# Who turns the gathered rows: VectorE's 32x32 blocks or TensorE's transposes, for four of the 28 expert visits of a mixture-of-experts kernel

## The chip, the core and the metric

The kernel runs on one core of a Trainium2 chip. Its time is the device time of one execution, in microseconds (us), median of three runs. The profile is of one further execution. The engines are called as the profile calls them: PE is TensorE (matmul; PEld is its weight load), DVE is VectorE, ACT is ScalarE, POOL is GpSimd and SP is SyncE.

## The reference, cut to what matters

```python
x = x + jnp.tanh(g_xattn[0]) * _L0_xattn_ref(ctx_1024, ctx_1024, _layernorm(x, axis=-1), ...)
x = x + jnp.tanh(g_ffn[0]) * _L0_ffn_ref(_layernorm(x, axis=-1), ...)
...
    # in _L0_ffn_ref: E = 16 experts, D = 256, DFF = 1024
    gates, idx = jax.lax.top_k(affinity, CAP)                    # after six Sinkhorn rounds
    expert_in = jnp.take_along_axis(x[:, None, :, :], idx[..., None], axis=2)
    h = jax.nn.gelu(jnp.einsum('becd,edf->becf', expert_in, w1) + b1[None, :, None, :])
    expert_out = jnp.einsum('becf,efd->becd', h, w2) + b2[None, :, None, :]
    out = out.at[jnp.arange(b)[:, None, None], idx].add(gates[..., None] * expert_out)
```

The change is in the last part, where each expert gathers its rows of x, puts them through two matrix products with a GELU between, and adds the result back into the output rows. Everything is float32; the products are split into a rounded part (`_hi`) and its remainder (`_lo`), three matmuls for one.

## The kernel before

Attention and routing come first (`attention_and_routing`, up to about 420 us of the span). In its last stretch the hidden products of the first half (h = 0) of experts 0 to 3 are already made and kept in `stash`. Then `experts` runs. Its work is a list of steps, `ORDER`; step q is (e, h, m): expert e, half h of its 1024 gathered rows (512 rows, HS), and m one of eight chunks of 128 hidden channels. Steps 0 to 51 are the mixed part, in which steps of h = 0 of experts 1 to 3, which take their hidden values from `stash`, alternate with steps of h = 1, which make theirs. From step 52 on every step makes its own hidden values. A step that does is here called a full step, the other kind a stash step. In the mixed part from step 4 on the even steps are full, the odd ones stash steps.

For a full step PE runs `hidden_step(q)`, six matmuls of 128x512 into `ex_hidden_ps`; ACT applies GELU (`hidden`) and rounds it (`h_hi`); DVE subtracts (`h_lo`); and PE, two steps later, runs `out_step(q)`, twelve matmuls of 128x256 into `out_ps` (h = 1) or `first_bank` (h = 0). For a stash step the first six matmuls are missing. Each engine works through its own list in order, and semaphores join them.

A visit is one (e, h) whose hidden values are made in this part: (0,1), (1,1), (2,1), (3,1), (4,0), (4,1) and so on, numbered from 0. The rows of visit n are gathered by POOL (`fetch_rows(n)`, four indirect DMAs) at step m = 0 of visit n-2. They have to be turned, so that the channels lie on the partitions: `turn_blocks` has DVE turn them in 16 pieces (`xT`, STREAM_TRANSPOSE), spread over the steps of the visit before. Then ACT rounds them (`round_x`, `ex_x_hi`, twice, k = 0 and 1), DVE subtracts (`split_x_lo`, `ex_x_lo`, twice), and the first hidden step of visit n waits for that (`x_done`). The rows of visit 0 and those of the stashed halves are turned by PE already, in the attention part (line 935, into `score_ps`).

Beside this, at steps listed in `SPLITS`, ACT rounds a chunk of the next expert's weights (`w_hi`) and POOL subtracts (`split_w_lo`, `w_lo`, line 1668). `SCALES` says at which steps ACT scales the finished rows of a half (`o_rows`), `ADDS` at which step POOL adds them into the output with four indirect DMAs (`add_rows`, line 1687), and `BIASED` where DVE adds b2 (`o_sum`). For the first four experts `scale_positions` puts the two scalings of a half at the first steps, from four after its last step on, that neither `SPLITS` nor `TURNS` has taken, and the adding one step after the second scaling, or eight after the last step, whichever is later. On POOL's list at one step the order is: fetch, `w_lo`, add. On PE's list a step is: hidden step q, out step q-2.

## Time and profile before

| | us |
|---|---|
| time, median of 3 runs (lowest, highest) | 1125.41 (1124.38, 1126.08) |
| time of the profiled execution | 1123.89 |
| its span | 1122.1 |
| PE busy in the span | 1067.2 (95%) |
| DVE busy | 791.1 (71%) |
| ACT busy | 705.7 (63%) |
| POOL busy | 681.0 (61%) |

The span is what the profiler saw from the first instruction to the last; the time of the same execution is 1.8 us more. Busy shares are means over parts that are bound by different things, so they only say that PE is the engine with the least room. What the change is worth has to be read where PE waits.

### The profile page before, as it was taken

How to read it: one execution, taken by the hardware profiler on the slowest of the kernel's cores; microseconds unless marked ns; L12 is line 12 of the kernel's file. 1: busy time of each engine (PE TensorE's matmuls, PEld its weight loads, DVE VectorE, ACT ScalarE, POOL GpSimd, SP SyncE). 2: the span in 40 equal slices, each digit the busy share in tenths (PEclk: the TensorE clock that was granted, in tenths of full speed). 3: DMA queues.
4: the chain of work that ended last, by engine and by line, in shares of the span. 5: the costliest groups of instructions: out<-in, count | busy, mean ns of one | idle time of the engine just before them, and what ended most of it. 6: DMA issues, size and time to landing. Idle time of an engine off the chain costs nothing.

```text
span 1122.1 us, 23991 instructions
## 1 busy us (share of the span) xinstructions
PE 1067.2 (95%) x9008; PEld 927.0 (83%) x9008; DVE 791.1 (71%) x1481; ACT 705.7 (63%) x1303; POOL 681.0 (61%) x665
## 2 busy tenths in 40 slices
PE   8999999999989878988999999999999999999996
PEld 7778788877777667887889989898898988998995
DVE  5556656578655658777788778877888778887852
ACT  3565666666524656776766666666666676666663
POOL 3234444433354854766867676777677777777654
PEclk9999999999989999999999999999999999999999
DMA  3122222212353322444535444444444444444333
GB/s 94 33 81 83 82 79 81 77 49 63 97 148 100 112 76 85 99 82 104 99 88 108 94 98 99 96 93 95 108 91 90 95 104 95 90 98 99 85 39 38
DMA packets 110322, 98.93 MB, mean 88 GB/s; under 512 B 12800, under 2 KB 104064, under 8 KB 110208
## 3 DMA queue, kind: packets, MB, share of 16 engines
q1 hardware_dynamic: 85632, 63.82, 19.2%
q0 software_dynamic: 24576, 33.57, 18.2%
q8 instruction: 73, 1.20, 0.4%
q14 instruction: 41, 0.34, 0.1%
HBM read 71.92 MB, written 25.43 MB: 87 GB/s over the span
## 4 chain that ended last, share of the span: by engine, by line
PE 34%; POOL 11%; issue 10%; DVE 4%; ACT 3%; POOLq 0%; ACTq 0%; DVEq 0%
PE ex_hidden_ps L1811 16%; PE first_bank L1819 9%; PE out_ps L1819 8%; POOL out_x L1687 5%; POOL x_rows L1676 3%; DVE h_lo L1782 3%; POOL w_lo L1668 3%; ACT hidden L1728 1%; DVE xT L1765 1%; ACT o_rows L1719 1%; ACT h_hi L1736 1%; ACT w_hi L1708 0%; DVE ex_x_lo L1753 0%; DVE o_sum L1775 0%; POOLq L1608 0%
## 5 line engine op out<-in xcount | busy, mean ns | idle before, releaser
L1782 DVE TENSOR_TENSOR h_lo<-hidden,h_hi 128x512 fp32r<-128x512 f32 x248 | 241.6, 976 | 146.0 <-ACT h_hi L1736 141.8
L1728 ACT ACTIVATE hidden<-ex_hidden_ps,consts 128x512 f32<-128x512 f32 x224 | 154.1, 688 | 193.3 <-PE ex_hidden_ps L1811 169.9
L1687 POOL DMA_INDIRECT out_x<-o_rows,slot_row x128 | 219.0, 1711 | 52.3 <-issue 33.3
L1668 POOL TENSOR_TENSOR w_lo<-w_in,w_hi 128x512 fp32r<-128x512 f32 x120 | 164.2, 1417 | 120.0 <-ACT w_hi L1708 117.6
L1765 DVE STREAM_TRANSPOSE xT<-x_rows 32x256 f32<-32x256 f32 x432 | 188.4, 436 | 15.1
L1811 PE MATMUL ex_hidden_ps<-ex_x_hi,w_hi 128*128 128x512 f32 x448 | 178.6, 399 | 2.6 <-POOL w_lo L1668 1.4
L1811 PE MATMUL ex_hidden_ps<-ex_x_lo,w_hi 128*128 128x512 f32 x448 | 177.4, 396 | 0.0
L1811 PE MATMUL ex_hidden_ps<-ex_x_hi,w_lo 128*128 128x512 f32 x448 | 174.7, 390 | 0.0
L1736 ACT ACTIVATE h_hi<-hidden 128x512 fp32r<-128x512 f32 x248 | 157.0, 633 | 23.1 <-ACT hidden L1728 0.8
L1819 PE MATMUL out_ps<-w_hi,h_hi 128*128 128x256 f32 x512 | 145.9, 285 | 15.4 <-DVE h_lo L1782 15.4
L1819 PE MATMUL out_ps<-w_hi,h_lo 128*128 128x256 f32 x512 | 145.5, 284 | 0.0
L1819 PE MATMUL out_ps<-w_lo,h_hi 128*128 128x256 f32 x512 | 145.3, 284 | 0.0
L1819 PE MATMUL first_bank<-w_hi,h_hi 128*128 128x256 f32 x480 | 136.3, 284 | 0.5 <-DVE h_lo L1782 0.4
L1819 PE MATMUL first_bank<-w_hi,h_lo 128*128 128x256 f32 x480 | 136.2, 284 | 0.0
L1819 PE MATMUL first_bank<-w_lo,h_hi 128*128 128x256 f32 x480 | 136.1, 284 | 0.0
L1676 POOL DMA_INDIRECT x_rows<-x_scratch,slot_row x104 | 114.0, 1096 | 34.7 <-issue 30.9
L1226 DVE TENSOR_REDUCE neg_max<-first_bank 128x4 f32<-128x480 f32 x128 | 77.7, 649 | 70.7 <-PE first_bank L866 70.7
L1819 PEld LDWEIGHTS out_ps<-w_hi,h_hi 128*128 128x128 f32 x512 | 98.1, 192 | 24.3 <-DVE h_lo L1782 19.2
L663 ACT ACTIVATE probT<-score_ps 120x512 f32<-120x512 f32 x128 | 69.5, 595 | 54.1 <-PE score_ps L882 54.1
L1819 PEld LDWEIGHTS out_ps<-w_lo,h_hi 128*128 128x128 f32 x512 | 98.3, 192 | 4.5
L1811 PEld LDWEIGHTS ex_hidden_ps<-ex_x_hi,w_lo 128*128 128x128 f32 x448 | 84.5, 189 | 19.4
L1819 PEld LDWEIGHTS out_ps<-w_hi,h_lo 128*128 128x128 f32 x512 | 98.3, 192 | 0.0
(215 smaller groups left out, 2333.7 us busy)
## 6 DMA issues: line engine op xcount, KB each, us to landing
w_in<-in_w SPq DMA_DIRECT2D x272, 128.0 KB, 2.3
recip_rows<-slot_index_scratch SPq DMA_DIRECT2D x64, 128.0 KB, 2.7
x_in<-in_x SPq DMA_DIRECT2D x16, 256.0 KB, 2.8
x_scratch<-x SPq DMA_DIRECT2D x32, 128.0 KB, 1.7
out_x<-x_out SPq DMA_DIRECT2D x16, 256.0 KB, 2.4
x_rows<-x_scratch,slot_row POOLq DMA_INDIRECT x128, 2.8
recip_rows<-in_w SPq DMA_DIRECT2D x16, 128.0 KB, 2.3
b<-in_b SPq DMA_DIRECT2D x16, 128.0 KB, 3.2
```

Of the source, the lines that this page charges most:

```text
L663: act.activation(probT[h][:, j, :], score_ps[i][0:KC, :], ACT.Exp, scale=SCALE).then_inc(exp_done, 1)
L1226: dve.tensor_reduce(neg_max[t][:, j, :], max_ps[i][:, 0:G * KC].rearrange("p (g k) -> p g k", k=KC), AX, ALU.max, negate=True).then_inc(ma ...
L1668: pool.tensor_tensor(w_lo[e % 2][:, m, :], w_in[m % W_RING][:, :], w_hi[e % 2][:, m, :].bitcast(F32), ALU.subtract).then_inc(w_done, 1)
L1676: pool.indirect_dma_start(out=x_rows[n % 2][t][:, :], out_offset=None, in_=keep["x2_rows"], in_offset=bass.IndirectOffsetOnAxis(ap=slot_ro ...
L1687: pool.indirect_dma_start(out=dram["out"], out_offset=bass.IndirectOffsetOnAxis(ap=slot_row[:, e, TS * h + t:TS * h + t + 1], axis=0), in_ ...
L1719: act.activation(o_rows[h][t][:, :], o_sum[h][:, t * D:t * D + D], ACT.Copy, scale=consts[:, e, M + TS * h + t:M + TS * h + t + 1]).then_i ...
L1728: act.activation(hidden[q % 2][:, :], hidden_ps[f % 2][:, :], ACT.Gelu_apprx_tanh, bias=consts[:, e, m:m + 1]).then_inc(gelu_done, 1)
L1736: act.activation(h_hi[q % 4][:, :], hidden[q % 2][:, :], ACT.Copy).then_inc(h_hi_done, 1)
L1765: dve.transpose(dst[j, :, :, i], src[i, :, :, j]).then_inc(x_turned, 1)
L1782: dve.tensor_tensor(h_lo[q % 4][:, :], hidden[q % 2][:, :], h_hi[q % 4][:, :].bitcast(F32), ALU.subtract).then_inc(h_done, 1)
L1811: ins = pe.matmul(hidden_ps[f % 2][:, :], w[e % 2][:, m, d * P:d * P + P], x[n % 2][:, d, :], start=(i == 0), stop=(i == 3 * KD - 1))
L1819: ins = pe.matmul(out_ps[h][t // 2][:, (t % 2) * D:(t % 2) * D + D], x[q % 4][:, t * P:t * P + P], w[e % 2][:, m, D:2 * D], start=(m == 0 ...
```

## The change

For the visits 1 to 4 (`BY_TENSOR = RAW = 4`; the second to the fifth), PE turns the rows in place of DVE: `turn_rows(n, k)` makes four transposes against the identity into a PSUM bank of its own (`xT_ps[k]`), after PE's out step at the steps in `TURNS`. These are now steps m = 1 (k = 0) and m = 3 (k = 1) of the visit before; until now ACT's `round_x` stood at m = 3 and m = 4 (m = 4 and 5 for visit 1). ACT and DVE read the turned rows of these visits from PSUM. The visits from 5 on are turned as before. Since `scale_positions` looks at `TURNS`, the scalings and addings of the first experts move too.

```diff
+BY_TENSOR = RAW
...
         for k in range(KD):
-            rounds[at[first_round + k]] = (n + 1, k)
-        done = 0
-        for q, share in shares:
-            blocks[q] = (n + 1, range(done, done + share))
-            done += share
+            rounds[at[2 * k + 1 if n + 1 <= BY_TENSOR else 3 + k]] = (n + 1, k)
+        if n + 1 > BY_TENSOR:
+            before, done = [AT[(*VISITS[n - 1], m)] for m in range(M)], 0
+            for q, share in ((before[5], 2), (before[6], 3), (before[7], 3), (at[0], 3), (at[1], 3), (at[2], 2)):
+                blocks[q] = (n + 1, range(done, done + share))
+                done += share
...
+        xT_ps = [bank(f"ex_xT_ps{k}") for k in range(KD)]
...
+        def turned(n, k):
+
+            if n <= BY_TENSOR:
+                return x_turned, KD * (n - 1) + k + 1
+            return blocks_turned, 4 * 4 * (n - BY_TENSOR)
+
+        def turned_rows(n, k):
+            return xT_ps[k][:, :] if n <= BY_TENSOR else xT[:, k, :]
...
-                act.wait_ge(x_turned, 4 * 4 * n)
-                act.activation(x_hi[n % 2][:, k, :], xT[:, k, :], ACT.Copy).then_inc(x_hi_done, 1)
+                act.wait_ge(*turned(n, k))
+                act.activation(x_hi[n % 2][:, k, :], turned_rows(n, k), ACT.Copy).then_inc(x_hi_done, 1)
...
-                dve.tensor_tensor(x_lo[n % 2][:, k, :], xT[:, k, :], x_hi[n % 2][:, k, :].bitcast(F32), ALU.subtract
+                dve.tensor_tensor(x_lo[n % 2][:, k, :], turned_rows(n, k), x_hi[n % 2][:, k, :].bitcast(F32), ALU.subtract
...
+            def turn_rows(n, k):
+                if k == 0:
+                    pe.wait_ge(rows_in[n % 2], 64 * (n // 2 + 1))
+                if n >= 2:
+                    pe.wait_ge(x_done, KD * (n - 2) + k + 1)
+                for t in range(TS):
+                    ins = pe.transpose(xT_ps[k][:, t * P:t * P + P], x_rows[n % 2][t][:, k * P:k * P + P], ident[:, :])
+                ins.then_inc(x_turned, 1)
...
                 if 2 <= q < len(ORDER) - HELD + 2:
                     out_step(q - 2)
+                if q in TURNS and TURNS[q][0] <= BY_TENSOR:
+                    turn_rows(*TURNS[q])
```

The first place is DVE at the start of `experts`, steps 0 to 3. Before, four blocks of visit 1 stand behind each of the four `h_lo`:

```order
L1782 TENSOR_TENSOR h_lo_7521<-hidden_7515,h_hi_7517 128x512
L1765 STREAM_TRANSPOSE xT<-x_rows_65 32x4x2x32 x4
L1782 TENSOR_TENSOR h_lo_7522<-hidden_7516,h_hi_7518 128x512
L1775 TENSOR_TENSOR o_sum_7528<-first_bank,b_7526 128x512 x2
L1765 STREAM_TRANSPOSE xT<-x_rows_65 32x4x2x32 x4
L1782 TENSOR_TENSOR h_lo_7523<-hidden_7515,h_hi_7519 128x512
L1765 STREAM_TRANSPOSE xT<-x_rows_65 32x4x2x32 x4
L1782 TENSOR_TENSOR h_lo_7524<-hidden_7516,h_hi_7520 128x512
L1765 STREAM_TRANSPOSE xT<-x_rows_65 32x4x2x32 x4
```

The same place in the changed kernel:

```order
L1786 TENSOR_TENSOR h_lo_7521<-hidden_7515,h_hi_7517 128x512
L1786 TENSOR_TENSOR h_lo_7522<-hidden_7516,h_hi_7518 128x512
L1779 TENSOR_TENSOR o_sum_7528<-first_bank,b_7526 128x512 x2
L1786 TENSOR_TENSOR h_lo_7523<-hidden_7515,h_hi_7519 128x512
L1758 TENSOR_TENSOR ex_x_lo_69<-ex_xT_ps,ex_x_hi_67 128x512
L1786 TENSOR_TENSOR h_lo_7524<-hidden_7516,h_hi_7520 128x512
```

All blocks are gone, and the first of the two `ex_x_lo` now stands among these steps, with its first input in PSUM.

The second place is PE in the same steps, where in the changed kernel four transposes stand between the hidden steps 1 and 2 (they stand at seven more places, each behind an out step; before there is nothing at these places):

```order
L1824 MATMUL ex_hidden_ps<-ex_x_hi_66,w_hi_72 128x512
L1824 MATMUL ex_hidden_ps<-ex_x_lo_68,w_hi_72 128x512
L1824 MATMUL ex_hidden_ps<-ex_x_hi_66,w_lo_73 128x512
L1810 MATMUL ex_xT_ps<-ident,x_rows_65 128x128 x4
L1824 MATMUL ex_hidden_ps<-ex_x_hi_66,w_hi_72 128x512
L1824 MATMUL ex_hidden_ps<-ex_x_lo_68,w_hi_72 128x512
```

The third place is POOL around the fetch of visit 4, in expert 2's turn (steps 27 to 37); `out_x` are the addings, `x_rows` the fetch, `w_lo` the weight splits. Before:

```order
L1687 DMA out_x<-o_rows_7533,slot_row 4096x256
L1676 DMA x_rows_64<-x_scratch,slot_row 128x256 x4
L1668 TENSOR_TENSOR w_lo_71<-w_in_56,w_hi_70 128x512
L1668 TENSOR_TENSOR w_lo_71<-w_in_57,w_hi_70 128x512
L1668 TENSOR_TENSOR w_lo_71<-w_in_58,w_hi_70 128x512
L1687 DMA out_x<-o_rows_7534,slot_row 4096x256
L1687 DMA out_x<-o_rows_7535,slot_row 4096x256
```

In the changed kernel:

```order
L1692 DMA out_x<-o_rows_7533,slot_row 4096x256
L1681 DMA x_rows_64<-x_scratch,slot_row 128x256 x4
L1673 TENSOR_TENSOR w_lo_71<-w_in_56,w_hi_70 128x512
L1673 TENSOR_TENSOR w_lo_71<-w_in_57,w_hi_70 128x512
L1673 TENSOR_TENSOR w_lo_71<-w_in_58,w_hi_70 128x512
L1673 TENSOR_TENSOR w_lo_71<-w_in_59,w_hi_70 128x512
L1673 TENSOR_TENSOR w_lo_71<-w_in_56,w_hi_70 128x512
L1692 DMA out_x<-o_rows_7534,slot_row 4096x256
L1692 DMA out_x<-o_rows_7535,slot_row 4096x256
```

Two weight splits now stand ahead of the adding that before came directly behind the third: the adding of (1,1) has moved from step 34 to 37. In the same way that of (0,1) moves from 18 to 21 and that of (2,1) from 50 to 53, while that of (0,0) moves forward, from 11 to 7, and so no longer stands directly ahead of the fetch at step 12. The addings of (1,0) at 27 and of (2,0) at 43 stay directly ahead of the fetches at 28 and 44.

## Rows read from the trace of the kernel before

**Rows 1.** Busy time by stretch: opening, mixed part, its end, later steps

```profile
core 0: us, PE busy (x) PEld busy (x) DVE busy (x) ACT busy (x) POOL busy (x), PEclk, DMA share, GB/s
420.30:443.08 22.78, 19.28 (x108) 16.78 (x109) 17.76 (x25) 12.56 (x22) 10.60 (x9) 0.93 0.27 81
443.08:553.48 110.40, 100.22 (x681) 92.09 (x680) 82.71 (x112) 83.45 (x146) 76.02 (x55) 0.98 0.45 97
...
431.40:434.80 3.40, 3.40 (x14) 2.92 (x13) 3.18 (x8) 0.99 (x2) 1.27 (x1) 0.50 0.39 122
...
523.60:526.90 3.30, 3.30 (x18) 3.30 (x17) 3.17 (x6) 3.16 (x6) 0.00 (x0) 0.50 0.23 71
...
600.00:1100.00 500.00, 498.57 (x3170) 451.46 (x3169) 388.18 (x600) 337.03 (x569) 360.09 (x255) 1.00 0.44 91
```

**Rows 2.** Waits of PE from 300 to 560 us, the longest

```profile
PE out_ps L1819 <- DVE h_lo L1782: 13.1, 7, 3.0
```

**Rows 3.** PE's timeline: the longer of these waits, in brackets

```profile
430.54 0.39 PE L1819 MATMUL out_ps<-w_hi,h_hi 128*128 128x256 f32 x1 [3.02 <-DVE h_lo L1782]
...
471.95 0.38 PE L1819 MATMUL out_ps<-w_hi,h_hi 128*128 128x256 f32 x1 [1.11 <-DVE h_lo L1782]
...
483.58 0.39 PE L1819 MATMUL out_ps<-w_hi,h_hi 128*128 128x256 f32 x1 [2.86 <-DVE h_lo L1782]
...
511.16 0.39 PE L1819 MATMUL out_ps<-w_hi,h_hi 128*128 128x256 f32 x1 [1.48 <-DVE h_lo L1782]
```

**Rows 4.** The chain that ended last: undisturbed steps, a restart, hidden step 22

```profile
447.50 1.39 PE ex_hidden_ps L1811 x6
448.89 1.43 PE out_ps L1819 x12
...
471.95 1.69 PE out_ps L1819 x12
...
475.08 1.40 PE ex_hidden_ps L1811 x6
```

**Rows 5.** DVE's timeline (start, us, line, operation)

```profile
424.02 1.83 DVE L1765 STREAM_TRANSPOSE xT<-x_rows 32x256 f32<-32x256 f32 x4
425.88 4.61 DVE L1782 TENSOR_TENSOR h_lo<-hidden,h_hi 128x512 fp32r<-128x512 f32 x1
...
478.01 5.52 DVE L1782 TENSOR_TENSOR h_lo<-hidden,h_hi 128x512 fp32r<-128x512 f32 x1 [0.29 <-ACT h_hi L1736]
```

**Rows 6.** POOL's timeline (an x3 row is three back to back)

```profile
426.19 3.73 POOL L1668 TENSOR_TENSOR w_lo<-w_in,w_hi 128x512 fp32r<-128x512 f32 x3
...
477.67 1.56 POOL L1687 DMA_INDIRECT out_x<-o_rows,slot_row  x1 [0.30 <-issue]
478.66 4.31 POOL L1668 TENSOR_TENSOR w_lo<-w_in,w_hi 128x512 fp32r<-128x512 f32 x3
...
506.77 3.77 POOL L1668 TENSOR_TENSOR w_lo<-w_in,w_hi 128x512 fp32r<-128x512 f32 x3
```

**Rows 7.** ACT's timeline: in the opening, and around step 34

```profile
424.50 0.63 ACT L1736 ACTIVATE h_hi<-hidden 128x512 fp32r<-128x512 f32 x1
...
438.79 0.64 ACT L1712 ACTIVATE ex_x_hi<-xT 128x512 fp32r<-128x512 f32 x1 [2.10 <-DVE xT L1765]
...
508.69 0.62 ACT L1708 ACTIVATE w_hi<-w_in 128x512 fp32r<-128x512 f32 x1
```

**Rows 8.** PE's timeline: a group of four transposes before experts begins

```profile
414.00 0.66 PE L935 MATMUL score_ps<-ident,x_rows 128*128 128x128 f32 x4 [0.58 <-DMA x_rows<-x_scratch,slot_row]
414.41 0.36 PE L1093 MATMUL first_bank<-w_hi,w_hi 128*128 128x256 f32 x1
```

**Rows 9.** Instructions by line: min/median/max ns, whole execution

```profile
L935 PE MATMUL score_ps<-ident,x_rows x40: 272/273/447, 330.2 to 416.5; 128*128 128x128 f32 x40
L1401 DVE TENSOR_TENSOR ex_x_lo<-score_ps,ex_x_hi x10: 690/692/692, 331.9 to 417.4; 128x512 fp32r<-128x512 f32 x10
L1753 DVE TENSOR_TENSOR ex_x_lo<-xT,ex_x_hi x54: 677/686/3993, 441.4 to 1081.0; 128x512 fp32r<-128x512 f32 x54
```

More of the change, by code:

```diff
@@ L1557, in turn_positions @@
         at = [AT[e, h, m] for m in range(M)]
-        if n == 0:
-            shares, first_round = ((at[0], 4), (at[1], 4), (at[2], 4), (at[3], 4)), 4
-        else:
-            before = [AT[(*VISITS[n - 1], m)] for m in range(M)]
-            shares = ((before[5], 2 if n > 1 else 0), (before[6], 3), (before[7], 3), (at[0], 3 if n > 1 else 4),
-                      (at[1], 3), (at[2], 2 if n > 1 else 3))
-            first_round = 3
-        for k in range(KD):
-            rounds[at[first_round + k]] = (n + 1, k)
-        done = 0
-        for q, share in shares:
-            blocks[q] = (n + 1, range(done, done + share))
-            done += share
+        for k in range(KD):
+            rounds[at[2 * k + 1 if n + 1 <= BY_TENSOR else 3 + k]] = (n + 1, k)
[4 more added lines that the diff above has]
+                done += share
     return rounds, blocks
@@ L1616, in bank @@
             return ctx.enter_context(nc.psum_tensor(name, [P, 512], F32))
-        slot_row, consts = keep["slot_row"], keep["consts"]
+        ident, slot_row, consts = keep["ident"], keep["slot_row"], keep["consts"]
         w_in, w_hi, w_lo, stash = (keep[n] for n in ("w_in", "w_hi", "w_lo", "stash"))
@@ L1635, in experts @@
         w_hi_done, w_done = sem("w_hi_done"), sem("w_done")
-        x_turned, x_hi_done, x_done = sem("x_turned"), sem("x_hi_done"), sem("x_done")
+        x_turned, blocks_turned, x_hi_done, x_done = (sem(n) for n in ("x_turned", "blocks_turned", "x_hi_done", "x_done"))
         hidden_done, gelu_done = sem("hidden_done"), sem("gelu_done")
@@ L1673, in fetch_rows @@
                 if n >= 3:
-                    pool.wait_ge(x_turned, 4 * 4 * (n - 2))
+                    pool.wait_ge(*turned(n - 2, KD - 1))
                 for t in range(TS):
@@ L1762, in turn_blocks @@
                         dve.wait_ge(rows_in[n % 2], 64 * (n // 2 + 1))
-                        if n >= 2:
-                            dve.wait_ge(x_done, KD * (n - 1))
-                    dve.transpose(dst[j, :, :, i], src[i, :, :, j]).then_inc(x_turned, 1)
+                        dve.wait_ge(x_done, KD * (n - 1))
+                    dve.transpose(dst[j, :, :, i], src[i, :, :, j]).then_inc(blocks_turned, 1)
             def add_b2(e, h):
```

## The prediction

> **What bounds the kernel now.** I read busy time by stretch first. From 600 us on PE is busy 498.57 of 500 us [rows 1]: whatever is won before is kept to the end, and nothing the change does later can win more. In the opening (420.30 to 443.08, the hidden step 8 starts at its end) and in the mixed part (443.08 to 553.48, the start of hidden step 53) PE is busy 19.28 of 22.78 and 100.22 of 110.40 us. Busy time flatters it, since it counts slow matmuls too, so I count the work. The chain gives the undisturbed steps: six hidden matmuls 1.39 us, twelve out matmuls 1.43 us [rows 4]. The opening holds 6 hidden and 6 out steps, 8.3 + 8.6 = 16.9 us; it lost 5.9. The mixed part holds 23 hidden and 45 out steps, 32.0 + 64.3 = 96.3 us; it lost 14.1.
>
> The waits say where: PE waited 13.1 us, seven times, and each time an out step waited for `h_lo` of DVE [rows 2]; four of them are 3.02, 1.11, 2.86 and 1.48 us [rows 3], the other three 4.6 together (the 2.86 and the 1.48 once more, an expert later, and a small one). After a wait an out step takes 1.69 for 1.43 us, 0.27 more [rows 4]. After the 3.02 and after one of the 2.86 us waits the granted clock was 0.50, that is 1.2 for 2.4 GHz, for some 3.3 us [rows 1]: 18 out matmuls took 3.30 us there, at 1.43/12 each they take 2.15, so such a stretch costs 1.15 us; the one in the opening, with hidden matmuls, about 1.5.
>
> Then DVE's and POOL's timelines side by side, to see why `h_lo` is late. A subtraction of this shape takes 0.69 us when nothing is in its way [rows 9]; at 425.88 it took 4.61 and at 478.01 5.52 [rows 5]. Both end some 0.57 us after a run of three `w_lo` of POOL: 426.19 + 3.73 = 429.92 against 430.49, and 478.66 + 4.31 = 482.97 against 483.53 [rows 6]. So while POOL subtracts, a DVE subtraction with both inputs in SBUF stands still, and DVE doesn't get in between POOL instructions that are back to back. Three are back to back because four or eight indirect DMAs stood ahead of them on POOL while ACT went on to round weights. The Trainium skill (page "SBUF — State Buffer", section on the ports) states it so: a shared port pair, an exclusive lock, which a DVE instruction with two SBUF inputs and a GpSimd instruction that reads SBUF contend for; the trace agrees, with the two ends 0.57 us after POOL's.
>
> The transposes are not what PE waits for in the mixed part: they run between the `h_lo`, and the five long waits are made by POOL's `w_lo`. In the opening they are: sixteen at 1.83 us for four [rows 5] are 7.3 us within four steps, and the second `h_lo` started at 425.88 only because four transposes stood ahead of it.
>
> **The change, part by part.**
>
> *Opening.* Removed from DVE: 16 transposes, 7.3 us. ACT finishes `h_hi` of step 1 at 424.50 + 0.63 = 425.13 [rows 7]; now `h_lo` of step 1 follows at once and is done at about 425.8, before POOL begins its run at 426.19. That removes the 3.02 us wait and the slow clock behind it. What is late next is `h_lo` of step 2: it is asked for at about 427.4 and stands still until 430.5. PE reaches its out step at 420.3 + 6.95 (five hidden steps) + 2.86 (two out steps) + 0.82 (transposes) = 431.0. It is covered by 0.5 us. The `w_lo` of step 3, at about 430.9, may hold `h_lo` of step 3 until 432.8 against 432.4: 0.4 us, and 0.27 for the restart. ACT no longer waits 2.10 us for the last block [rows 7]. Opening after: 16.9 + 0.8 + 0.7 = 18.4, against 22.78: 4.4 us won.
>
> *Price of the transposes.* The nearest row is the same operation ahead of `experts`: a group of four starts at 414.00 and the next matmul at 414.41 [rows 8], so 0.41 us for a group, 0.82 for a visit; 3.3 us in all, two groups of the eight in the opening. Bounds: 0.41 below, since matmuls don't overtake; above, each by its duration of 273 ns [rows 9], one behind another, 1.09 a group or 8.7 in all. I take 0.41, since that row has the same neighbours and the same shape. The Trainium skill (page "TensorE: Matmul & The Clock Gate", Part 4) gives about 275 ns for one in a kernel's context; read as a price one after another that would be 8.8 us in all and would leave nothing of the gain, and read as a duration it agrees with the 273 ns, of which the rows show most overlapped.
>
> *Mixed part, DVE.* 48 transposes, 22 us, leave DVE. I cost that at nothing: they lay in DVE's idle time before `h_hi`. The two `ex_x_lo` of a visit read PSUM now. Those of the attention part did too: 690 to 692 ns for all ten, while those with both inputs in SBUF reach 3993 [rows 9]. So they are no longer held by POOL; PE waits for neither.
>
> *Mixed part, ACT.* `round_x` reads PSUM at no other price, but now waits for PE's transposes, which stand behind out step q-2: hidden step q starts at 0, the transposes end at 1.39 + 1.43 + 0.41 = 3.2; ACT, after GELU and `h_hi`, is there at 3.0. ACT loses 0.3 us six times; its list for two steps takes about 3.7 us of PE's 4.26, and that hides it. Without that cover it would be 1.8.
>
> *Mixed part, POOL.* This is the larger part, and it comes from `SCALES` and `ADDS`. How long PE waits for a run of `w_lo`: `h_lo` of step 22 is asked for at 478.01, 2.9 us after its hidden step at 475.08 [rows 4, 5], is done 0.7 later, and is needed after a pair of steps (1.39 + 2 x 1.43 = 4.26) and a hidden step, at 5.7; so 2.0 us of standing still are free.
> - The adding of (0,0) goes from 11 to 7 and leaves the fetch at 12. Instead of eight DMAs and three `w_lo`, four DMAs and two `w_lo`, then four and two. The wait of 1.11 us becomes 0 to 1.6 and 0 to 1.0; together I take 1.0.
> - The addings of (0,1) and (1,1) came directly behind three `w_lo` and left three behind them: 2.86 us each. Now at 21 and 37, POOL has caught up and two are left behind each: one of 1.25 us less, 1.6 each.
> - The fetches 4 and 5 keep their eight DMAs, with 1.48 us each. But now no adding follows their third `w_lo`: ACT had the fourth weight chunk ready at 508.69 + 0.62 = 509.31, before the third `w_lo` ended at 506.77 + 3.77 = 510.54 [rows 6, 7]. So a fourth is chained on, 1.25 us more, less the 0.5 us by which two groups of transposes put off PE: 2.2 each.
>
> Waits after: 1.0 + 1.6 + 2.2 + 1.6 + 2.2 = 8.6, restarts 5 x 0.27 = 1.4, transposes 6 x 0.41 = 2.5, and 1.1 us of the 14.1 lost before that the rows leave unexplained (14.1 less 10.2 of waits (the 13.1 without the opening's 3.3, and 0.4 of `first_bank`), 1.6 of restarts and 1.15 of clock). That is 13.6 against 14.1, or 0.5 us won: the moved addings pay for the transposes and little more.
>
> *Later.* Visits from 5 on are unchanged. The adding of (2,1) at 53 meets full steps, whose slack is larger (7.0 us from hidden to out step): nothing.
>
> **The sum** is 4.4 + 0.5 = 4.9 us off, say 5.0: the profiled execution's 1123.89 would be 1118.9. It lies 1.5 below the median of 1125.41; against that, 1120.4.
>
> **The rivals.** A measurement of this kernel tells 0.2%, 2.3 us, from no change.
> - *The waits mostly go.* If DVE without transposes slips `h_lo` in ahead of POOL's runs, as in the opening, the mixed part keeps only 2.5 of transposes and 2 or 3 of waits of its 14.1. For it: a run of POOL begins at one time only, and 0.3 us decide. Against: the long ones were asked for by ACT, with DVE idle 0.29 us before [rows 5]. Gain 7 to 12: 1113 to 1118.
> - *The longer runs of `w_lo` slow the clock.* Four back to back make a wait of 2.7, near the 2.86 after which the clock fell once in two. Two such waits cost 2 x (0.5 + 1.15) = 3.3, a third from an adding 1.15: gain about 0.5. 1125.
> - *No gain in the opening*, if POOL holds the port before its run shows (at 478.01 `h_lo` already stood still, 0.65 ahead of the run [rows 5, 6]). At 425.88 it did too, 0.3 ahead; 425.15 would have to be 1.0 ahead, while POOL is between two DMAs. Then 3.0 + 1.5 come back: gain 0.5.
> - *Slower, through ACT.* `round_x` stands on ACT ahead of the GELU of the stash step and of `w_hi`, and behind a wait for PE. If out step q-2 is itself held, ACT is held as long, and so is the next `h_hi`: the wait counts twice. It decides from 5.0 / 6 = 0.8 us a group; at 1.5 a group the mixed part loses 9 and the kernel is 4 slower: 1129. Against: at three of the six groups no row of POOL is due.
> - *Transposes at their full duration*: 8.7 for 3.3, gain -0.4; 1126. The page named above would have this.
>
> **How the numbers follow.** Forecast 0.50 (gain 3.5 to 6.5, 1119 to 1122); waits go 0.17; a gain of 2.3 to 3.5 between the cases 0.07; clock 0.10; no gain in the opening 0.05; full duration 0.03; slower 0.08. Faster than 0.2%: 0.50 + 0.17 + 0.07 and a little of the clock's case, 0.76; same 0.16; slower 0.08. The range leaves out 0.08 above and some of the 0.17 below: 1115.5 to 1125.
>
> **What would show it.** In the changed profile hidden step 8 starts at 438.7 +- 0.7, no granted clock of 0.50 stands between 424 and 440, and `h_lo` of step 1 takes 0.69. The groups of transposes are followed 0.41 to 0.5 us later by the next matmul. PE's waits for `h_lo` are five or six, none over 2.9, about 9 us; POOL shows a run of four `w_lo` behind the fetches 4 and 5 and of two behind the addings of (0,1) and (1,1). `ex_x_lo` from PSUM never exceeds 0.7. Wrong would be: a wait for `ex_xT_ps` on ACT of over 1 us at several groups, or runs of three behind the moved addings.

## The result, and the profile after

The changed kernel takes 1115.13 us (median of 4 runs, 1114.41 to 1116.53) beside 1125.74 of the kernel before on the same chip (4 runs): a ratio of 0.9905, with an interval of 0.989 to 0.992. Measured again (after_again, below) it was 1116.42 (6 runs, 1113.04 to 1118.02) beside 1123.86: 0.9926 (0.9909 to 0.9943). So it is faster by 7 to 11 us. The forecast was 5.0 us, 1120.4, and the range ended at 1115.5; the first measurement lies just under it. The profiled execution of after took 1116.53 us, the slowest of the four, and its span is 1114.7. So the two profiles, 1123.89 and 1116.53, hold 7.4 us of the difference.

The table by stretch, cut at the starts of the hidden steps 0, 8, 53 and 57, is the first to read; it answers to [rows 1].

```profile
core 0: us, PE busy (x) PEld busy (x) DVE busy (x) ACT busy (x) POOL busy (x), PEclk, DMA share, GB/s
419.01:440.72 21.71, 19.70 (x116) 17.70 (x117) 11.24 (x11) 14.63 (x26) 10.13 (x9) 0.92 0.33 88
440.72:546.56 105.84, 101.11 (x705) 93.21 (x703) 55.60 (x60) 81.66 (x140) 75.80 (x55) 1.00 0.47 100
546.56:557.84 11.28, 11.28 (x75) 10.25 (x73) 7.96 (x16) 6.83 (x12) 6.55 (x5) 1.00 0.41 82
428.90:433.00 4.10, 4.10 (x20) 3.92 (x20) 2.72 (x5) 1.87 (x4) 0.00 (x0) 0.58 0.50 141
```

In the timeline of before the same four hidden steps start at 420.36, 443.08, 553.32 and 566.05. So:

| stretch, us | before | after | change | forecast |
|---|---|---|---|---|
| opening, hidden 0 to 8 | 22.72 | 21.71 | -1.0 | -4.4 |
| mixed part, hidden 8 to 53 | 110.24 | 105.84 | -4.4 | -0.5 |
| its end, hidden 53 to 57 | 12.73 | 11.28 | -1.45 | 0 |

The three give -6.9 us. Hidden step 0 itself starts 1.35 us earlier in this execution, and from hidden step 57 to about 600 us 0.69 is lost again; from there to the end each hidden step of after starts 7.5 us before its counterpart. Not one of the three terms of the forecast is right in this execution. Hidden step 0 starts anywhere from 418.80 to 422.68 in the twelve profiles of this case, and no cause was looked for; so what follows compares stretches, not positions in the span.

PE's waits, by the view that groups them, are the second to read. In [rows 2] they were 13.1 us, seven times.

```profile
PE first_bank L1832 <- DVE h_lo L1786: 3.7, 3, 1.7
PE out_ps L1832 <- DVE h_lo L1786: 2.0, 1, 2.0
PE out_ps L1832 <- DVE o_sum L1779: 1.0, 1, 1.0
```

And PE's timeline gives their places (in brackets, as in [rows 3]):

```profile
428.68 0.39 PE L1832 MATMUL out_ps<-w_hi,h_hi 128*128 128x256 f32 x1 [2.00 <-DVE h_lo L1786]
...
456.03 0.36 PE L1832 MATMUL out_ps<-w_hi,h_hi 128*128 128x256 f32 x1 [0.97 <-DVE o_sum L1779]
...
463.04 0.38 PE L1832 MATMUL first_bank<-w_hi,h_hi 128*128 128x256 f32 x1 [0.66 <-DVE h_lo L1786]
...
486.95 0.39 PE L1832 MATMUL first_bank<-w_hi,h_hi 128*128 128x256 f32 x1 [1.68 <-DVE h_lo L1786]
...
524.01 0.39 PE L1832 MATMUL first_bank<-w_hi,h_hi 128*128 128x256 f32 x1 [1.33 <-DVE h_lo L1786]
```

The last two stand behind the moved addings of (0,1) and (1,1). Behind the fetches 4 and 5, where before PE waited 1.48 us each and where 2.2 each was forecast, there is none.

The opening, on DVE and then on POOL, beside [rows 5, 6]:

```profile
422.06 0.76 DVE L1786 TENSOR_TENSOR h_lo<-hidden,h_hi 128x512 fp32r<-128x512 f32 x1 [4.89 <-ACT h_hi L1741]
423.82 4.80 DVE L1786 TENSOR_TENSOR h_lo<-hidden,h_hi 128x512 fp32r<-128x512 f32 x1 [1.00 <-ACT h_hi L1741]
```

```profile
422.10 0.94 POOL L1681 DMA_INDIRECT x_rows<-x_scratch,slot_row  x1 [0.30 <-issue]
423.35 0.94 POOL L1681 DMA_INDIRECT x_rows<-x_scratch,slot_row  x1 [0.30 <-issue]
424.30 3.77 POOL L1673 TENSOR_TENSOR w_lo<-w_in,w_hi 128x512 fp32r<-128x512 f32 x3
```

No transpose stands ahead of the second `h_lo` now, and still it took 4.80 us and not 0.69: it started 0.48 us before the run of `w_lo` shows, and stood still until 0.55 after its end. PE waited 2.00 us, the granted clock fell to a mean of 0.58 in the 4.1 us behind (the last row of the first table), and of the 4.4 us forecast 1.0 was left.

### The profile page after: what moved, and what is told of

Its sections match the earlier page's. It is cut to its first block, busy times and chain, and to the rows that moved or that the text cites. A ratio compares the mean times of both kernels' runs of the same rounds, so it can differ in the third digit from the quotient of the medians.

```text
span 1114.7 us, 23991 instructions
## 1 busy us (share of the span) xinstructions
PE 1069.1 (96%) x9040; PEld 929.7 (83%) x9040; DVE 752.9 (68%) x1417; ACT 706.2 (63%) x1303; POOL 679.5 (61%) x665
## 3 DMA queue, kind: packets, MB, share of 16 engines
q0 software_dynamic: 24576, 33.57, 18.4%
## 4 chain that ended last, share of the span: by engine, by line
PE 36%; POOL 11%; issue 10%; ACT 3%; DVE 2%; POOLq 0%; ACTq 0%
PE ex_hidden_ps L1824 17%; PE first_bank L1832 10%; PE out_ps L1832 9%; POOL out_x L1692 5%; POOL x_rows L1681 3%; POOL w_lo L1673 3%; DVE h_lo L1786 2%; ACT hidden L1733 1%; ACT o_rows L1724 1%; ACT w_hi L1713 0%; ACT h_hi L1741 0%; PE ex_xT_ps L1810 0%; ACT hidden L1736 0%; POOLq L1603 0%; DVE o_sum L1779 0%
## 5 line engine op out<-in xcount | busy, mean ns | idle before, releaser
L1786 DVE TENSOR_TENSOR h_lo<-hidden,h_hi 128x512 fp32r<-128x512 f32 x248 | 238.8, 964 | 177.8 <-ACT h_hi L1741 174.2
L1769 DVE STREAM_TRANSPOSE xT<-x_rows 32x256 f32<-32x256 f32 x368 | 160.5, 436 | 13.1
L1832 PEld LDWEIGHTS first_bank<-w_hi,h_hi 128*128 128x128 f32 x480 | 91.5, 191 | 9.2 <-DVE h_lo L1786 4.9
```

The source lines that it names most:

```text
L1769: dve.transpose(dst[j, :, :, i], src[i, :, :, j]).then_inc(blocks_turned, 1)
L1786: dve.tensor_tensor(h_lo[q % 4][:, :], hidden[q % 2][:, :], h_hi[q % 4][:, :].bitcast(F32), ALU.subtract).then_inc(h_done, 1)
L1832: ins = pe.matmul(out_ps[h][t // 2][:, (t % 2) * D:(t % 2) * D + D], x[q % 4][:, t * P:t * P + P], w[e % 2][:, m, D:2 * D], start=(m == 0 ...
```

## The experiments

Two explanations of the mixed part were set against each other at first, A and B of the expectations: the moved addings bring the gain (A), or DVE's relief from its transposes does (B). C, set up for blocks_back, is B with a way named: DVE's time itself, or how long POOL's DMAs take. All kernels compute the whole of the reference; ratios are to the kernel before on the same chip.

**Only the order of before (turn_only).** The changed kernel, with the scalings and addings where they were:

```diff
-    taken, scales, adds = set(SPLITS) | set(TURNS), {}, {}
+    turns = {AT[(*VISITS[n], m)] for n in range(RAW) for m in ((3, 4) if n else (4, 5))}
+    turns |= {q for q, (n, k) in TURNS.items() if n > RAW}
+    taken, scales, adds = set(SPLITS) | turns, {}, {}
```

> The changed kernel with the scalings and addings back at the steps of before (addings at 11, 18, 34, 50). Theory A: the mixed part has the waits of before (1.1 to 2.9 us, 10.2 together) and 2.6 us of transposes, so hidden step 8 to 53 takes 109.5 to 113 us and only the opening's 1.0 us is won: ratio 0.998 to 1.003. Theory B: it keeps most of the gain, stretch 105 to 107, ratio 0.990 to 0.994.

Measured: 1116.16 us, 0.9930 (0.9914 to 0.9946). As a whole that is what B expected, but not where B had it. The opening took 18.45 us, what the prediction had for it, and the end of the mixed part 11.28; the mixed part took 109.40, only 0.8 less than before, where B said 105 to 107 and A 109.5 to 113.

**Only the moved addings (sched_only).** The kernel before, whose `scale_positions` takes m = 1 and 3 of each visit for the turns, as the changed kernel's does; the transposes stay on DVE:

```diff
-    taken, scales, adds = set(SPLITS) | set(TURNS), {}, {}
+    turns = {AT[(*VISITS[n], m)] for n in range(RAW) for m in (1, 3)}
+    turns |= {q for q, (n, k) in TURNS.items() if n > RAW}
+    taken, scales, adds = set(SPLITS) | turns, {}, {}
```

> The kernel before, with its transposes on VectorE, but with the scalings and addings at the steps where the change puts them (addings of (0,0), (0,1), (1,1), (2,1) at steps 7, 21, 37, 53). Theory A, the moved addings make the gain of the mixed part: its stretch from hidden step 8 to 53 falls from 110.2 us by 4.4 and, without TensorE's six groups of transposes, by 2.6 more, to 103 to 105; the kernel is 5 to 8 us faster than before (ratio 0.993 to 0.9955). Theory B, the relief of VectorE makes it: the stretch stays within 1.5 us of 110.2 and the ratio is 0.999 to 1.001.

Measured: 1128.91 us, 1.0038 (1.0023 to 1.0053): slower. A had 103 to 105 us for the mixed part, B 110.2 within 1.5; it took 112.67 us, 2.4 more than before, and PE's waits from 415 to 570 us sum to 16.1, for 14.1 before:

```profile
PE first_bank L1821 <- DVE h_lo L1784: 8.1, 5, 2.2
PE out_ps L1821 <- DVE h_lo L1784: 5.2, 3, 3.0
PE out_ps L1821 <- DVE o_sum L1777: 1.7, 1, 1.7
PE first_bank L1821 <- DVE o_sum L1777: 1.1, 2, 0.5
```

So neither explanation holds by itself in the mixed part:

| mixed part, us | DVE turns | PE turns |
|---|---|---|
| addings where they were | 110.24 (before) | 109.40 (turn_only) |
| addings moved | 112.67 (sched_only) | 105.84 (after) |

The move costs 2.4 us with the transposes on DVE and is worth 3.6 with them on PE; PE's turning is worth 0.8 us in the old order and 6.8 in the new. Of the 4.4 us most belongs to the two together. Part of it is the clock: its mean over the mixed part is 0.98 in the three other kernels, one slow stretch each, and 1.00 in after.

**DVE's transposes put back (blocks_back).** turn_only, in which DVE also makes its 64 transposes of before at their old places, into `xT`, which nobody reads for these visits, and the fetches wait for them too:

```diff
-        if n + 1 > BY_TENSOR:
-            before, done = [AT[(*VISITS[n - 1], m)] for m in range(M)], 0
...
+        if n == 0:
+            shares = (at[0], 4), (at[1], 4), (at[2], 4), (at[3], 4)
...
                 if n >= 3:
                     pool.wait_ge(*turned(n - 2, KD - 1))
+                    pool.wait_ge(blocks_turned, 4 * 4 * (n - 2))
```

> The kernel of turn_only (changed kernel, scalings and addings at the steps of before), in which VectorE again makes its 64 transposes of visits 1 to 4 at their old places, into xT, where nobody reads them; the fetches wait for them too. TensorE's transposes are what is used. Theory C, what is won is VectorE's time, directly or because its transposes hold up GpSimd's DMAs: the gain of turn_only goes and the kernel is at before or up to 4 us slower (ratio 0.999 to 1.004, stretch from hidden step 8 to 53 at 111 to 114 us, GpSimd's eight DMAs from adding (1,0) to the end of fetch 4 take 12.9 us as before and not 12.3). Rival, it is won because ex_x_lo reads PSUM and the turned rows are there sooner: the gain stays, ratio 0.992 to 0.995.

Measured: 1124.31 us, 1.0007 (0.9991 to 1.0022), nothing left of the gain; opening 22.5, mixed part 111.62. PE does the same in both kernels and both read the turned rows from PSUM, so DVE's relief is worth 4.0 us in the opening and 2.2 in the mixed part, in the old order of the addings (in the new one no run parts it from the read from PSUM). This pair shows how. First turn_only, the eight DMAs from the adding of (1,0) to the fetch 4, DVE and then POOL:

```profile
491.82 0.68 DVE L1788 TENSOR_TENSOR h_lo<-hidden,h_hi 128x512 fp32r<-128x512 f32 x1
...
499.21 0.69 DVE L1788 TENSOR_TENSOR h_lo<-hidden,h_hi 128x512 fp32r<-128x512 f32 x1 [0.53 <-ACT h_hi L1743]
```

```profile
489.91 1.56 POOL L1694 DMA_INDIRECT out_x<-o_rows,slot_row  x1
491.77 1.55 POOL L1694 DMA_INDIRECT out_x<-o_rows,slot_row  x1 [0.30 <-issue]
493.63 1.55 POOL L1694 DMA_INDIRECT out_x<-o_rows,slot_row  x1 [0.30 <-issue]
...
497.34 1.01 POOL L1683 DMA_INDIRECT x_rows<-x_scratch,slot_row  x1 [0.30 <-issue]
498.66 0.98 POOL L1683 DMA_INDIRECT x_rows<-x_scratch,slot_row  x1 [0.31 <-issue]
```

And blocks_back, with everything 5.5 us later:

```profile
497.44 1.37 DVE L1778 STREAM_TRANSPOSE xT<-x_rows 32x256 f32<-32x256 f32 x3
498.84 0.69 DVE L1795 TENSOR_TENSOR h_lo<-hidden,h_hi 128x512 fp32r<-128x512 f32 x1
...
502.90 0.69 DVE L1795 TENSOR_TENSOR h_lo<-hidden,h_hi 128x512 fp32r<-128x512 f32 x1 [1.02 <-ACT h_hi L1749]
...
504.72 0.69 DVE L1795 TENSOR_TENSOR h_lo<-hidden,h_hi 128x512 fp32r<-128x512 f32 x1 [0.52 <-ACT h_hi L1749]
```

```profile
499.13 1.83 POOL L1700 DMA_INDIRECT out_x<-o_rows,slot_row  x1 [0.30 <-issue]
501.26 1.55 POOL L1700 DMA_INDIRECT out_x<-o_rows,slot_row  x1 [0.30 <-ACT o_rows L1732]
503.12 1.36 POOL L1689 DMA_INDIRECT x_rows<-x_scratch,slot_row  x1 [0.30 <-issue]
504.78 1.48 POOL L1689 DMA_INDIRECT x_rows<-x_scratch,slot_row  x1 [0.30 <-issue]
```

It isn't the transposes that lengthen a DMA: the one at 501.26 began while three of them ran (500.50 to 501.88) and took 1.55 as ever. They only push one `h_lo` from 491.82 (1.91 us after the first of the eight DMAs) to 498.84 (3.43 after it), and the third DMA, at 499.13, now begins while that `h_lo` reads: 1.83 for 1.55. So the fifth comes 0.28 later and begins within the `h_lo` at 502.90, 1.36 for 1.01; and so does the sixth within that at 504.72, 1.48 for 0.98. Together 1.13 us, the eight take 13.39 for 12.26, the run of three `w_lo` starts 1.13 later against PE's steps, and PE's wait behind it is 1.31 us in blocks_back and 0.21 in turn_only. The fetch 5 repeats it (1.30 and 0.21): 2.2 us, as much as the whole difference in the mixed part. The kernel before shows the same push: `h_lo` at 497.33, the third DMA at 497.63 with 1.83. So C holds in its result, and the way there is one more than it said: through the time at which `h_lo` reads.

**One visit by PE (first_only).** turn_only with `BY_TENSOR = 1`.

> TensorE turns the rows of visit 1 only; scalings and addings at the steps of before. If the opening is worth the 4.3 us that turn_only shows in it (hidden step 0 to 8 in 18.4 us for 22.7) and the mixed part stays as it was (110 us), it is 3.5 to 4.5 us faster than before, ratio 0.996 to 0.997. If the h_lo of step 1 loses the port in most executions, as in the profile of the changed kernel, only about 1 us: 0.999.

Measured: 1121.91 us, 0.9975 (0.9962 to 0.9989). Opening 18.45, 4.3 us less than before; but the mixed part, whose instructions are those of before, took 111.53 for 110.24, and so the gain was 2.2 us in the medians and not the 3.5 to 4.5 expected. Its waits for `h_lo` sum to 10.1 us, before's to 10.2 (1.48 and 2.85 first, for 1.11 and 2.86 in [rows 3], and a small one less). What parts the two is the granted clock: before, it fell behind one of the two waits of 2.86 us, here behind both.

```profile
core 0: us, PE busy (x) PEld busy (x) DVE busy (x) ACT busy (x) POOL busy (x), PEclk, DMA share, GB/s
481.90:485.20 3.30, 3.30 (x18) 3.30 (x18) 3.13 (x7) 3.12 (x7) 0.00 (x0) 0.53 0.29 91
522.50:525.80 3.30, 3.30 (x18) 3.30 (x17) 3.14 (x7) 3.12 (x7) 0.00 (x0) 0.50 0.32 95
```

One such stretch was priced at 1.15 us in the prediction, and 1.29 is the difference.

**No fetch in the first steps (late_fetch).** The changed kernel with visit 2's rows fetched at step 4, behind the `w_lo` of step 3:

```diff
-                if m == 0 and (e, h) in VISIT_NO and VISIT_NO[e, h] + 2 < len(VISITS):
+                if m == 0 and q > 0 and (e, h) in VISIT_NO and VISIT_NO[e, h] + 2 < len(VISITS):
                     fetch_rows(VISIT_NO[e, h] + 2)
+                if q == 4:
+                    fetch_rows(2)
```

> The changed kernel, with the fetch of visit 2 moved on GpSimd from step 0 to step 4. If the h_lo of step 1 (4.80 us) stands still because GpSimd's fetch ahead of it piles up three w_lo and holds the port before the first of them shows, then it takes about 0.7 to 2 us now, TensorE's wait of 2.00 us goes, the granted clock does not fall behind it, and the kernel is 2.5 to 3.5 us faster than the changed one: about 1112, ratio to before 0.987 to 0.989. Rival: three w_lo, one per step, hold back three h_lo in turn; then the wait comes back in pieces and less than 1 us is won (ratio 0.990).

Measured: 1113.16 us, 0.9902 (0.9886 to 0.9918). The opening took 17.88 us, each `h_lo` in it 0.69, and of the changed kernel's waits only that of 2.00 is gone; the mixed part took 105.87, as after. In one stretch, and in that alone, 3.8 us less than the profiled execution of after. The medians differ by 2.0 and 3.3 us (1115.13 and 1116.42), so the ratio ended above the 0.987 to 0.989 expected.

**Each group of transposes twice (twice).**

```diff
-                for t in range(TS):
+                for t in (*range(TS), *range(TS)):
```

> The changed kernel, with each group of TensorE's transposes issued twice over (32 more). At 0.41 us a group, as the next matmul's start showed, eight more groups cost 3.3 us at most; where a wait for VectorE follows they are hidden, so 1.5 to 3.3 us slower than the changed kernel (ratio to before 0.992 to 0.9935). If each transpose costs its full 0.27 us, 8.7 us slower (ratio 0.998).

Measured: 1119.77 us, 0.9958 (0.9942 to 0.9973), 3.3 us over a second measurement of the changed kernel and 4.6 over the first, at or above the end of the 1.5 to 3.3 expected. Eight transposes start at 423.52 and the next matmul at 424.31: 0.79 us. In the changed kernel four start at 421.86 and the next matmul at 422.21, 0.35; a pair of steps takes 4.69 us with a group and 4.26 without, so 0.43 in all. Eight groups more are 3.4 us by that. At the 1.09 of the rival it would have been 8.7. The mixed part took 110.83, 5.0 more where six groups lie: 2.6 by their price, the rest by new waits (four of `first_bank`, 6.3 us together, for 3.7). Two of these, 1.48 us each, stand behind the fetches 4 and 5, where the changed kernel had none: the `h_lo` that got through at 502.66 there starts at 501.75 here, 0.01 behind the start of the run, and stands still. In the opening this execution won what after lost (18.73 us for 21.71, see below), so the totals can't be read as the price of a group; the 0.79 and 0.35 us can.

**POOL's DMAs spread one by one (spread).** The changed kernel, in which each of the fetches 2 to 5 and of the addings up to (2,1) is cut into its four DMAs, one at every step or every second one:

```diff
+FETCH_ONE = {AT[(*VISITS[n - 2], m)] + (4 if n == 2 else 0): (n, (m,)) for n in range(3, 6) for m in range(4)}
+FETCH_ONE.update({4 + 2 * t: (2, (t,)) for t in range(4)})
+ADD_ONE = {5 + 2 * t: (0, 0, (t,)) for t in range(4)}
+for e in range(RAW - 1):
+    ADD_ONE.update({16 * e + 17 + 2 * t: (e, 1, (t,)) for t in range(4)})
+    ADD_ONE.update({16 * e + 25 + 2 * t: (e + 1, 0, (t,)) for t in range(4) if e < RAW - 2})
...
```

(The rest of the edit lets `fetch_rows` and `add_rows` take one tile at a time.)

> The changed kernel, with GpSimd's indirect DMAs of the opening and the mixed part (fetches 2 to 5, addings of (0,0) to (2,1)) spread one by one over the steps, at most two between two w_lo. If waits for h_lo come from runs of w_lo piled up behind groups of four and eight DMAs, no run of more than two w_lo is left, the mixed part falls from 105.8 to 99 to 101 us (96.3 of work and 2.6 of transposes), and the kernel is 7 to 10 us faster than the changed one: 1104 to 1108, ratio 0.982 to 0.986. Rival: each DMA next to a w_lo holds the port as well and h_lo is delayed a little at every step; then the gain is under 3 us.

Measured: 1106.98 us, 0.9856 (0.9834 to 0.9877), better than both kernels, by 16 to 17 us against before, and in the range expected. The stretches, opening and mixed part:

```profile
419.89:437.73 17.84, 17.84 (x116) 16.26 (x117) 7.24 (x11) 14.63 (x26) 8.71 (x7) 1.00 0.29 86
437.73:537.66 99.93, 99.79 (x704) 93.21 (x703) 42.83 (x61) 81.13 (x139) 78.09 (x60) 1.00 0.53 112
```

DVE is busy 42.83 us in the mixed part for 55.60 in after, with 61 instructions for 60: 12.8 us of standing still are gone. PE waits for nobody but its own queue (0.9 us, at the start), and the 99.93 us are close to the 96.3 of steps and 2.6 of transposes.

**The same spreading with the transposes on DVE (spread_before, spread_before2).** The edit above made to the kernel before, with the scalings at the steps of the changed kernel, once with the fetch 2 at the steps 4, 6, 8 and 10, once with it at the steps 0 to 3 (`FETCH_ONE.update({t: (2, (t,)) for t in range(4)})`).

> The kernel before, transposes on VectorE, with the scalings of the changed kernel and the same spreading of GpSimd's DMAs. If the waits come from the runs alone, the transposes cost VectorE nothing that TensorE would see, and without TensorE's own transposes the mixed part falls to 97 to 99 us: as fast as spread or up to 2 us faster, ratio 0.980 to 0.985. If VectorE with the transposes is close to what bounds a pair of steps, some waits stay: ratio 0.986 to 0.992, and turning by TensorE is worth the difference.

Measured: 1121.94 us, 0.9981 (0.9969 to 0.9993), outside both ranges expected. It doesn't tell what it was made for: the fetch 2 lands too late for DVE, which waited 8.4 us for `x_rows`, and PE 8.5. So the second:

> spread_before again, with the fetch of visit 2 mended: one DMA at each of the steps 0 to 3 (in spread_before it came so late that VectorE's first block of visit 2 waited 8.4 us for it). Without that wait and the slow clock behind it, it should be 8 to 10 us faster than spread_before: ratio 0.989 to 0.991. If spreading alone were enough it would reach spread, 0.9856 or less, since it saves TensorE 3.3 us of transposes; if VectorE's transposes still cost TensorE waits of about 0.5 us each and a slower opening, it stays 2 to 5 us behind spread.

Measured: 1112.40 us, 0.9889 (0.9872 to 0.9905). Opening 22.6 us, mixed part 101.4, for 17.8 and 99.9 in spread, so the transposes on PE are worth 1.5 us in the mixed part beside POOL's DMAs spread out. The 4.8 of the opening are less clear, since the fetch 2 stands elsewhere in spread. The two kernels differ by 5.4 us in the medians and 3.7 by the ratios (they ran on different chips). The 101.4 for 110.24 say how much of before's mixed part was the lumps of DMAs: 8.9 us. The scalings have moved as well, so this isn't the price of the lumps alone.

**The changed kernel again (after_again).**

> The changed kernel once more, to have it beside the others and to see a second execution's opening. Nothing is altered. If the opening is a race for the port between the h_lo of step 1 and GpSimd's last DMA of the fetch, a profile shows hidden step 0 to 8 in either 18.4 or 21.7 us, and the rest (hidden step 8 to 57, 117.1 us) the same to 0.1 us; the ratio is 0.989 to 0.992.

Measured: 1116.42 us, 0.9926. The mixed part is 105.83 us, the same to 0.01; the opening 20.17, neither of the two values expected, with a wait of 2.03 us in the same place as the 2.00 of after. But the granted clock didn't fall behind it (1.00 from 429.8 to 434.0, where after had 0.58 in 4.1 us), and that goes with the 1.5 us between 20.17 and 21.71, which is also what the prediction had for a slow clock in the opening.

## Why the prediction missed

**What bounds the kernel: right.** PE waited for `h_lo` that POOL held up, and what was won before 600 us was kept.

**Opening, 4.4 us: the size is right where POOL's run comes late enough, and that was taken as certain.** Where the second `h_lo` isn't held, the opening took 18.45 us (turn_only, first_only) for the 18.4 forecast. In after and after_again it was held. Which it is, is decided one instruction earlier. In after the first `h_lo` starts at 422.06, 0.04 us before POOL's third DMA, takes 0.76, and the DMA takes 0.94; so the fourth DMA (423.35) is well under way when the second `h_lo` comes at 423.82. In turn_only, with the same instructions on both engines:

```profile
421.85 0.69 DVE L1788 TENSOR_TENSOR h_lo<-hidden,h_hi 128x512 fp32r<-128x512 f32 x1 [4.88 <-ACT h_hi L1743]
423.61 0.69 DVE L1788 TENSOR_TENSOR h_lo<-hidden,h_hi 128x512 fp32r<-128x512 f32 x1 [1.07 <-ACT h_hi L1743]
```

```profile
421.89 1.47 POOL L1683 DMA_INDIRECT x_rows<-x_scratch,slot_row  x1 [0.30 <-issue]
423.66 1.46 POOL L1683 DMA_INDIRECT x_rows<-x_scratch,slot_row  x1 [0.30 <-issue]
425.14 3.79 POOL L1675 TENSOR_TENSOR w_lo<-w_in,w_hi 128x512 fp32r<-128x512 f32 x3
```

Here the third DMA is the one that waits, 1.47, so the fourth begins behind the second `h_lo` and waits too, and the run begins 6.34 us after hidden step 0, in after 5.29. A lead of the first `h_lo` of 0.04 to 0.06 us won against the third DMA in five kernels (0.04 in turn_only, 0.05 in before, sched_only and first_only, 0.06 in the run twice), one of 0.04 lost in three (after, after_again, blocks_back): what parts them is at the limit of the trace's hundredths. The prediction had put the run at 426.19 because that is where it stood; but that place was itself made by the DMA at 423.46 that took 1.46. Its rival "no gain in the opening, if POOL holds the port before its run shows" came true in part, with a hold shown 0.48 us ahead of the run. How often an execution of after wins isn't known; that the second measurement spans 5 us, and late_fetch 1.9, goes with it but proves nothing.

**Transposes, 0.41 a group: right**, 0.43.

**ACT, 0.3 us a group and hidden: right at five groups of the six, not at one.** `round_x` waited for `ex_xT_ps` 0.40 us five times, but 1.61 at the first group of the mixed part and 2.20 at the second of the opening. Both stand behind an out step that PE itself had waited for. The one of 1.61 puts off the next `h_hi`, and its `h_lo` comes 0.27 us behind the start of a run of two `w_lo`:

```profile
458.18 0.60 ACT L1717 ACTIVATE ex_x_hi<-ex_xT_ps 128x512 fp32r<-128x512 f32 x1 [1.61 <-PE ex_xT_ps L1810]
...
459.48 0.63 ACT L1741 ACTIVATE h_hi<-hidden 128x512 fp32r<-128x512 f32 x1
```

```profile
460.14 2.85 DVE L1786 TENSOR_TENSOR h_lo<-hidden,h_hi 128x512 fp32r<-128x512 f32 x1 [2.85 <-ACT h_hi L1741]
```

PE's wait of 0.66 at 463.04 is for this `h_lo`. So the rival by way of ACT, where a wait of PE counts twice, did come, once and small: its condition is met at 456.03, and the chain that ended last runs through these instructions. In turn_only, where no wait of PE stands ahead of that group, `round_x` waits 0.40 there.

**Mixed part, the addings: right behind (0,1) and (1,1), low for the first cluster.** 1.6 each forecast, 1.68 and 1.33 measured, behind runs of two as forecast; 1.0 for the first cluster, 1.63 measured (0.97 and 0.66).

**Mixed part, the fetches 4 and 5, 2.2 us each: this step failed.** There was no wait there, where the sum had 4.4 of its 8.6 us of waits; that alone is more than the 4.1 us by which the mixed part was forecast too long (13.6 us over its steps forecast, 105.84 - 96.3 = 9.5 measured). Two things were wrong. The fourth `w_lo` was taken to be chained to the third; POOL's timeline of after shows it came 0.34 us behind, since ACT was later:

```profile
503.56 3.79 POOL L1673 TENSOR_TENSOR w_lo<-w_in,w_hi 128x512 fp32r<-128x512 f32 x3
507.68 1.37 POOL L1673 TENSOR_TENSOR w_lo<-w_in,w_hi 128x512 fp32r<-128x512 f32 x1 [0.34 <-ACT w_hi L1713]
```

And the wait of 1.48 of before was carried over as if the run kept its place against PE. It didn't. The place is a sum of three times (first plus second less third column), and three kernels bear out what it gives for the wait, from before's 1.48 (us, by the timelines):

| | first adding DMA after hidden 28 | eight DMAs | hidden 28 to 34 | run after hidden 34 | PE's wait |
|---|---|---|---|---|---|
| before | 2.99 | 12.86 | 12.95 | 2.90 | 1.48 |
| blocks_back | 2.99 | 13.39 | 13.21 | 3.17 | 1.31 |
| turn_only | 2.99 | 12.26 | 13.21 | 2.04 | 0.21 |
| after | 1.94 | 13.14 | 13.21 | 1.87 | none |

The out step 34 lies behind one more group of transposes in the last three, 0.43 us of slack. From before's 1.48: with 3.17, 1.48 + 0.27 - 0.43 = 1.32 (1.31 measured); with 2.04, 0.19 (0.21); with 1.87, 0.02 (none). The sum takes it that the same `h_lo` is held; the run twice shows that with another one held there is a wait again. So on PE the transposes cost less than their price where PE would have waited anyway; and the run came 1.03 us earlier against the steps in after, since PE had just lost 1.93 us behind the moved adding (hidden 26 to 28 takes 6.19 for 4.26) of which the adding of (1,0) on POOL lost only 0.9 (it starts 1.05 earlier against PE's steps). The waits of a visit aren't independent terms: one that holds PE and not POOL pays for the next. With the moved addings and the transposes on DVE (sched_only) PE did wait 2.09 and 1.72 us behind these two fetches, near the 2.2 forecast: the price fits a kernel in which DVE still turns, and it was kept for one in which it doesn't. The rival "the waits mostly go" (1113 to 1118) was the nearest, with the gain in the right place and for another reason than it gave.

**DVE, 48 transposes of the mixed part at nothing: wrong by 2.2 us** in the old order of the addings (blocks_back). They lie mostly in DVE's idle time; but one group of three ahead of each of the two fetches pushes an `h_lo` onto a DMA of POOL, and that was enough.

**Later, nothing: wrong by 1.45 us.** Before, `ex_x_lo` of visit 4 (both inputs in SBUF) at 558.22 took 3.99 us beside a run of POOL, in the 12.73 us; after, all eight that read PSUM keep their time, as the prediction said they would, without counting this one:

```profile
L1758 DVE TENSOR_TENSOR ex_x_lo<-xT,ex_x_hi x46: 678/686/3432, 571.8 to 1073.4; 128x512 fp32r<-128x512 f32 x46
L1758 DVE TENSOR_TENSOR ex_x_lo<-ex_xT_ps,ex_x_hi x8: 677/680/684, 430.3 to 546.6; 128x512 fp32r<-128x512 f32 x8
```

turn_only and blocks_back have the same 11.28 us, first_only, where this visit is read from SBUF, 12.73: between these kernels it is the read from PSUM. But spread_before2, which reads from SBUF too, also has 11.28; its `ex_x_lo` meets no run of POOL (551.22, 0.68 us). So either will do, the read from PSUM or no lump at that place.

## What to carry to other kernels

Where two engines contend for a port, write down for each wait the starts of both against the steps of the engine that waits, as a sum of times, and put the change through that sum, before a wait is carried over as a number; a term within a few hundredths of deciding belongs into the range with its whole price. Long lumps of instructions on the engine that holds the port (here four or eight indirect DMAs, behind which three subtractions come back to back) were worth more here than whose work it is: cutting them up took some 12 us off the kernel before and another 6 to 9 off the changed one, 16 to 17 with the change. Work that lies in idle time can still cost, if something is queued behind it. And two parts of one change are to be measured apart and together: here the move alone cost time and paid only with the other part.

## What the runs showed of the hardware

- **A subtraction of DVE with both inputs in SBUF holds up an indirect DMA on POOL that begins within it.** Of the fetches' DMAs of before, from 415 us on, 52 began with no such subtraction and no transpose under way and took 0.94 to 1.01 us. Of 47 that began within one, 44 took 1.11 to 1.46, and it is the rest of the subtraction that counts: with 0.36 us left 1.18, with 0.46 left 1.31, with 0.64 left 1.46, so the DMA ends 0.82 to 0.85 us after it. The other three (0.95 to 0.98) began in its first 0.02 us or its last 0.03. Counted from the timelines of DVE and POOL; those of after and blocks_back show the same steps.
- **A STREAM_TRANSPOSE, one input in SBUF, doesn't**: 7 DMAs that began within one took 0.95 to 0.99. The Trainium skill ("SBUF — State Buffer", section "Who interferes with whom") says that a DVE instruction with at most one SBUF input, outside the modes that use both ports, doesn't contend with GpSimd, and this case agrees. It also says that `tensor_tensor` was not seen to stall a DMA from GpSimd, since the one takes the read half of the shared pair and making descriptors needs the write half, which the page calls inferred; an indirect DMA is held up here, by up to 0.5 us, and the measurement decides. (An indirect DMA is given its row numbers in `slot_row`; whether reading them is the reason was not tried.)
- **POOL's hold shows ahead of its run of `w_lo`.** An `h_lo` asked for 0.48 us before the run, during the last indirect DMA, stood still (4.80 us); so did one 0.08 us ahead (blocks_back, 4.39). One asked for 0.90 us ahead got through (502.66, 0.69, in after). The DMA by itself doesn't hold: in after 103 `h_lo` began while an indirect DMA ran behind which the next DMA came, and all took 0.68 to 0.69 us, two of them 0.47 us into a fetch's DMA, like the one that stood still. So it takes a subtraction queued directly behind the DMA. Where a subtraction came directly (within 0.03 us) behind a fetch's DMA, over all profiles, an `h_lo` that began 0.50 us or less ahead of it stood still and one 0.59 or more ahead got through; behind an adding's DMA, whose records overlap the run's by some 0.5 us, one at up to 0.67 ahead stood still and one at 0.85 or more got through.
